# The folded rope weights and the cross attention's scores as 64x64 tiles of the TensorE array

**Profiler page.** The page is one execution under the profiler, slowest core; times in us unless marked ns, Lnnn a source line. Parts: engine busy times, 40 slices in busy tenths (PEclk is TensorE's granted clock), DMA queues, the critical chain, the costliest instruction groups (busy, mean ns, idle before and its releaser), DMA issues.

```text
span 933.6 us, 12240 instructions
## 1 busy us (share of the span) xinstructions
PE 879.8 (94%) x4304; PEld 680.2 (73%) x4304; DVE 672.5 (72%) x1422; ACT 279.8 (30%) x498; POOL 170.7 (18%) x134
## 2 busy tenths in 40 slices
PE   5999999998999999999988899999999999999994
PEld 4966677764786657866655778888888888888873
DVE  3576886898868897778968786656666666666557
ACT  4421143110432103311145432323232323233232
POOL 4025600345003451024612200000000000000021
PEclk9999999999999999999999999999999999999997
DMA  9310000000000100000040014010212011000001
GB/s 296 129 35 0 1 2 1 31 16 16 0 0 0 45 14 1 1 1 24 3 144 35 23 20 153 24 73 1 78 42 54 19 58 55 18 10 1 1 23 68
DMA packets 16611, 35.35 MB, mean 38 GB/s; under 512 B 5681, under 2 KB 6577, under 8 KB 16177
## 3 DMA queue, kind: packets, MB, share of 16 engines
q1 hardware_dynamic: 16560, 34.72, 10.9%
HBM read 30.07 MB, written 2.36 MB: 35 GB/s over the span
## 4 chain that ended last, share of the span: by engine, by line
PE 42%; DVE 6%; issue 2%; ACT 0%; POOL 0%; ACTq 0%; DVEq 0%
PE ps L240 13%; PE ps L242 13%; PE ps L241 13%; DVE small L252 1%; PE ps L1465 1%; DVE fst L465 1%; PE ps L1456 1%; DVE hc L503 0%; DVE x2T_all L489 0%; DVE small L258 0%; PE ps L1431 0%; DVE su L497 0%; DVE fsm L256 0%; DVE small L1079 0%; PE ps L1441 0%
## 5 line engine op out<-in xcount | busy, mean ns | idle before, releaser
L497 DVE TENSOR_TENSOR su<-sg,ps 128x512 f32<-128x512 f32 x96 | 66.0, 687 | 132.9 <-PE ps L242 131.7
L1024 DVE TENSOR_TENSOR prod<-ps,ropeq 128x512 f32<-128x512 f32 (+1 forms) x224 | 142.5, 683 | 14.1 <-PE ps L242 12.3
L732 POOL TENSOR_TENSOR roped<-prod 128x512 f32<-128x512 f32 x96 | 121.8, 1283 | 164.0 <-DVE prod L1024 163.6
L240 PE MATMUL ps<-y_hi,f_hi 128*128 128x512 f32 x384 | 150.1, 391 | 0.0
L242 PE MATMUL ps<-y_hi,f_lo 128*128 128x512 f32 x384 | 149.5, 389 | 0.0
L241 PE MATMUL ps<-y_lo,f_hi 128*128 128x512 f32 x384 | 149.4, 389 | 0.0
L367 ACT ACTIVATE sg<-ps 128x512 f32<-128x512 f32 x96 | 57.4, 598 | 262.7 <-PE ps L242 262.7
L1392 PE MATMUL ps<-roped,m_w 128*128 128x512 f32 x192 | 91.9, 604 | 9.7 <-POOL roped L732 7.0
L240 PE MATMUL ps<-xT_hi,a_hi 128*128 128x512 f32 x192 | 84.5, 440 | 2.8 <-DVE xT_lo L949 2.8
L242 PEld LDWEIGHTS ps<-y_hi,f_lo 128*128 128x128 f32 x384 | 72.1, 188 | 15.1
L241 PEld LDWEIGHTS ps<-y_lo,f_hi 128*128 128x128 f32 x384 | 72.1, 188 | 14.9
(11 more groups left out here) (157 smaller groups left out, 1399.2 us busy)
## 6 DMA issues: line engine op xcount, KB each, us to landing
cb<-routing SPq DMA_DIRECT2D x32, 256.0 KB
f_raw<-in_L_ffn_gate_up_proj SPq DMA_DIRECT2D x8, 768.0 KB, 5.2
f_raw<-in_L_ffn_down_proj SPq DMA_DIRECT2D x8, 384.0 KB, 6.0
xb<-in_x SPq DMA_DIRECT2D x4, 512.0 KB, 3.8
lq<-in_L_xattn_Wq SPq DMA_DIRECT2D x1, 2048.0 KB, 13.2
x2T_all<-in_L_xattn_Wo SPq DMA_DIRECT2D x1, 2048.0 KB, 12.2
x2T_all<-x2T SPq DMA_DIRECT2D x4, 512.0 KB, 3.4
out<-res SPq DMA_DIRECT2D x4, 512.0 KB, 2.6
```

Of the source, the lines that this page charges most:

```text
L240: pe.matmul(dst, l_hi, r_hi, start=first, stop=False, skip_group_check=check)
L497: dve.tensor_tensor(su[:, k % 2], sg[:, k % 2], bank(2 * (k % 2) + 1), ALU.mult).then_inc(s_su, 1)
L732: pool.tensor_tensor(roped[:, p % 2, k], prod[:, 2 * k], prod[:, 2 * k + 1], ALU.add)\
L1024: return dve.tensor_tensor(t64(prod[o, dst, :]), t64(ps[r, src, :]), ropeq[r, table, :].unsqueeze(1).broadcast_to((r.stop - r.start, SEQS, ...
```

**Old kernel.**

- time, median of 3 runs: 937.31 us (935.73 to 937.69)
- the profiled execution's own time: 935.39 us
- its span: 933.6 us
- PE (TensorE matmul) busy: 879.8 us, 94%
- PEld (TensorE weight load) busy: 680.2 us, 73%
- DVE (VectorE) busy: 672.5 us, 72%
- ACT (ScalarE) busy: 279.8 us, 30%
- POOL (GpSimd) busy: 170.7 us, 18%

**Computes.**

```python
q_hk = (hidden_q @ Wq.T).reshape(Bv, Sv, H, K)
q_big = jnp.einsum('bshk,hkq->bshq', q_hk, w_kc_q)            # 16 heads x 192
q_big = _apply_rope(q_big, sin_q[None, :, None, :], cos_q[None, :, None, :])
kv_r = _apply_rope(kv_c, sin_k[None], cos_k[None])            # 64 latent channels
q_r = jnp.einsum('bshq,hqr->bhsr', q_big, W_qr)
k_r = jnp.einsum('bld,hdr->bhlr', kv_r, W_kr)
scores = jnp.einsum('bhsr,bhlr->bhsl', q_r, k_r)
attn = jax.nn.softmax(scores, axis=-1)
ctx_c = jnp.einsum('bhsl,bld->bhsd', attn, kv_r)
```

**Modification.** Each head's 192 query channels are reordered at the host so that a pair's three chunks of 128 hold, in their upper and lower 64 rows, the same channels of the two heads. The third chunk now holds both rope partners of 32 channels; it is multiplied by two tables, and M gets a fourth block of 64 rows per head that takes the second product, so that GpSimd adds only two of three chunks. M is stored per head as four 64 x 64 blocks. `latent_q` then runs, for each of the four blocks, four matmuls of a 64 x 64 tile by 256 columns: two heads (rows of the array) by two halves of the tokens (columns of the array), into two PSUM banks. The scores run per pair as four 64 x 64 tiles by 64 columns. The rows of the two heads land in another order, which the output projection's weights follow. The raw weights are loaded without gaps to be zeroed, `fold_a` has two matmuls per step in place of three, and the routing logits and two x2 transposes use other banks and places in the order.

```diff
@@ -74,7 +74,7 @@
...
     a_lo = sb(att, "a_lo", [P, KC, PAIRS, 3 * P], F32R)
-    m_w = sb(att, "m_w", [P, PAIRS, 3 * P])
+    m_w = sb(att, "m_w", [P, PAIRS, 4 * DC])
     ropeq = sb(att, "ropeq", [P, 6, SEQ])
...
@@ -87,12 +87,12 @@
...
     u_w = sb(att, "u_w", [P, PAIRS, D])
-    roped = sb(att, "roped", [P, 2, 3, BT])
+    roped = sb(att, "roped", [P, 2, 4, BT])
     kv = sb(att, "kv", [P, SEQS, DC])
...
     bdT = sb(att, "bdT", [P, SEQS, P])
-    prod = sb(att, "prod", [P, 6, BT])
+    prod = sb(att, "prod", [P, 4, BT])
     x1 = sb(att, "x1", [P, TILES, D])
...
@@ -164,7 +165,9 @@
...
     KV_BANKS = (3, 5)
-    LOGITS = ps[:, 7, KC * P:KC * P + TILES * EXPERTS]
+    LOGITS = ps[:, 5, 0:TILES * EXPERTS]
+    m_bank = lambda g, h: 4 + (g + h) % 2
+    q_bank = lambda p, h: (6 if p < PAIRS - 1 else 2, 7)[h]
     LAST_LOGITS = ps[:, 4, 0:TILES * EXPERTS]
...
@@ -637,15 +640,8 @@
...
 
-        qr, kr = a["L0_xattn_W_qr"], a["L0_xattn_W_kr"]
-        sp.wait_ge(s_zero, 1)
-        for dst, src in (
-            (l_qr[0:64, :, 0, 0:96], qr[:, :, 0, 0:96]), (l_qr[0:64, :, 1, 0:96], qr[:, :, 0, 96:192]),
-            (l_qr[64:128, :, 0, 96:128], qr[:, :, 1, 0:32]), (l_qr[64:128, :, 1, 96:128], qr[:, :, 1, 96:128]),
-            (l_qr[64:128, :, 2, 0:64], qr[:, :, 1, 32:96]), (l_qr[64:128, :, 2, 64:128], qr[:, :, 1, 128:192]),
-            (r_kr[0:64, :, 0:64], kr[:, :, 0, :]), (r_kr[64:128, :, 64:128], kr[:, :, 1, :]),
-        ):
-            sp.dma_start(dst, src).then_inc(s_raw2, 16)
+        sp.dma_start(x2f[:, 0:2048], a["L0_xattn_W_qr"]).then_inc(s_raw2, 16)
+        sp.dma_start(x2f[:, 2048:2560], a["L0_xattn_W_kr"]).then_inc(s_raw2, 16)
         for dst, name in ((mask[:], "mask"), (ropek[:], "ropek"), (wp[:], "L0_attn_Wp")):
...
@@ -656,7 +652,7 @@
...
         sp.dma_start(alpha[:], a["L0_ffn_layer_alpha"].broadcast_to((P, 1))).then_inc(s_tables, 16)
-        sp.wait_ge(s_mps, PAIRS)
+        sp.wait_ge(s_mps, PAIRS // 2)
         sp.dma_start(raw_wo, a["L0_xattn_Wo"]).then_inc(s_raw3, 16)
...
@@ -691,10 +687,9 @@
...
     def _(pool):
-        pool.memset(x2f, 0.0).then_inc(s_zero, 1)
         pool.memset(bd[:, :, :], 0.0).then_inc(s_zero, 1)
         pool.wait_ge(s_const, 3 * 16)
-        pool.wait_ge(s_zero, 2)
+        pool.wait_ge(s_zero, 1)
         cosk = ropek[:, 0, :].unsqueeze(1).broadcast_to((P, SEQS, DC))
...
@@ -725,7 +720,7 @@
...
             for p in range(PAIRS):
-                for k in range(3):
+                for k in range(2):
                     pool.wait_ge(s_rp, 24 * b + 3 * p + k + 1)
...
@@ -795,9 +790,12 @@
...
             tanh(b, 1)
-            for p in range(PAIRS):
-                act.wait_ge(s_mps, p + 1)
-                act.activation(m_w[:, p, :], ps[:, 4 + p % 2, 0:384], ACT.Copy).then_inc(s_m, 1)
+            for g in range(PAIRS // 2):
+                act.wait_ge(s_mps, g + 1)
+                for h in range(2):
+                    act.activation(m_w[64 * h:64 * h + 64, 2 * g:2 * g + 2, :],
+                                   ps[64 * h:64 * h + 64, m_bank(g, h), :].rearrange("p (r n) -> p r n", r=2),
+                                   ACT.Copy).then_inc(s_m, 1)
             for i in range(2, 6):
...
@@ -818,15 +816,21 @@
...
             if later:
-                x2T_out(b - 1, 2, 6)
+                x2T_out(b - 1, 2, 5)
             else:
...
                 act.wait_ge(s_qr, 8 * b + p + 1)
-                act.activation(lq[:, p], bank(6 + p % 2), ACT.Copy).then_inc(s_lq, 1)
+                if p < PAIRS - 1:
+                    act.activation(lq[:, p].rearrange("p (h n) -> p h n", h=2), ps[:, 6:8, 0:256], ACT.Copy)\
+                        .then_inc(s_lq, 1)
+                else:
+                    act.activation(lq[:, p, 0:256], ps[:, q_bank(p, 0), 0:256], ACT.Copy)
+                    act.activation(lq[:, p, 256:512], ps[:, q_bank(p, 1), 0:256], ACT.Copy).then_inc(s_lq, 1)
                 if later and p == 0:
-                    x2T_out(b - 1, 3, 7)
+                    x2T_out(b - 1, 3, 2)
                     act.activation(x1[:], xn[:], ACT.Copy).then_inc(s_x1c, 1)
+                if later and p == 2:
                     act.wait_ge(s_lsub, b)
...
@@ -1020,10 +1024,9 @@
...
 
-        def times(dst, src, table, r=slice(0, P), o=slice(0, P)):
+        def times(dst, src, table):
             return dve.tensor_tensor(
-                t64(prod[o, dst, :]), t64(ps[r, src, :]),
-                ropeq[r, table, :].unsqueeze(1).broadcast_to((r.stop - r.start, SEQS, SEQ)), ALU.mult)
+                t64(dst), t64(bank(src)), ropeq[:, table, :].unsqueeze(1).broadcast_to((P, SEQS, SEQ)), ALU.mult)
 
...
@@ -1033,24 +1036,25 @@
...
                 for k in range(3):
-                    if p >= 1:
-                        dve.wait_ge(s_rope, 24 * b + 3 * p - 2 + k)
                     if k < 2:
+                        if p >= 1:
+                            dve.wait_ge(s_rope, 16 * b + 2 * p - 1 + k)
                         dve.wait_ge(s_q, 24 * b + 3 * p + 2)
-                        times(2 * k, f + k, 2 * k)
-                        times(2 * k + 1, f + 1 - k, 2 * k + 1).then_inc(s_rp, 1)
+                        times(prod[:, 2 * k], f + k, 2 * k)
+                        times(prod[:, 2 * k + 1], f + 1 - k, 2 * k + 1).then_inc(s_rp, 1)
                     else:
+                        if p >= 2:
+                            dve.wait_ge(s_qr, 8 * b + p - 1)
                         dve.wait_ge(s_q, 24 * b + 3 * p + 3)
-                        times(4, f + 2, 4)
-                        times(5, f + 2, 5, slice(64, 128), slice(0, 64))
-                        times(5, f + 2, 5, slice(0, 64), slice(64, 128)).then_inc(s_rp, 1)
+                        times(roped[:, p % 2, 2], f + 2, 4)
+                        times(roped[:, p % 2, 3], f + 2, 5).then_inc(s_rp, 1)
                 if later and p == 0:
                     norm2(b - 1, 3)
-                if later and p == 1:
+                if later and p == 2:
                     shift_logits(b - 1, LOGITS)
-                if later and 2 <= p < 5:
-                    route(b - 1, 2 * p - 4)
-                    route(b - 1, 2 * p - 3)
+                if later and 3 <= p < 6:
+                    route(b - 1, 2 * p - 6)
+                    route(b - 1, 2 * p - 5)
             own.restart()
...
@@ -1058,7 +1062,7 @@
...
             if t == 0:
-                dve.wait_ge(s_rope, 24 * b + 24)
+                dve.wait_ge(s_rope, 16 * b + 16)
             if t >= 2:
...
@@ -1290,13 +1294,17 @@
...
         def fold_m():
-            pe.wait_ge(s_raw2, 8 * 16)
-            for p in range(PAIRS):
-                if p >= 2:
-                    pe.wait_ge(s_m, p - 1)
-                for t in range(3):
-                    mm = pe.matmul(ps[:, 4 + p % 2, t * P:(t + 1) * P], l_qr[:, p, t, :], r_kr[:, p, :],
-                                   start=True, stop=True)
+            pe.wait_ge(s_raw2, 2 * 16)
+            for g in range(PAIRS // 2):
+                if g >= 2:
+                    pe.wait_ge(s_m, 2 * g - 2)
+                for p in (2 * g, 2 * g + 1):
+                    for k in range(4):
+                        for h in range(2):
+                            r = slice(64 * h, 64 * h + 64)
+                            o = (p % 2 * 4 + k) * DC
+                            mm = pe.matmul(ps[r, m_bank(g, h), o:o + DC], l_qr[r, p, k, :], r_kr[r, p, :],
+                                           start=True, stop=True)
                 mm.then_inc(s_mps, 1)
...
@@ -1308,13 +1316,11 @@
...
                 l = [raw_wq[:, 2 * p + h, kc * P:(kc + 1) * P] for h in range(2)]
-                w0 = raw_kcq[:, 2 * p, :].rearrange("p (g q) -> p g q", g=2)
-                w1 = raw_kcq[:, 2 * p + 1, :].rearrange("p (g q) -> p g q", g=2)
-                ab = o[:, 0:256].rearrange("p (g q) -> p g q", g=2)
-                pe.matmul(ab[:, :, 0:96], l[0], w0, start=True, stop=True)
-                pe.matmul(ab[:, :, 96:128], l[1], w1[:, :, 0:32], start=True, stop=True)
-                pe.matmul(o[:, 256:384].rearrange("p (g q) -> p g q", g=2), l[1], w1[:, :, 32:96],
-                          start=True, stop=True).then_inc(s_aps, 1)
+                for h in range(2):
+                    mm = pe.matmul(o.rearrange("p (k n) -> p k n", k=3)[:, :, 64 * h:64 * h + 64], l[h],
+                                   raw_kcq[:, 2 * p + h, :].rearrange("p (k n) -> p k n", k=3),
+                                   start=True, stop=True)
+                mm.then_inc(s_aps, 1)
 
...
@@ -1322,10 +1328,11 @@
...
                     pe.wait_ge(s_u, i - 1)
-                for p in (2 * i, 2 * i + 1):
+                for c in (2 * i, 2 * i + 1):
                     for h in range(2):
-                        mm = pe.matmul(ps[64 * h:64 * h + 64, 4 + i % 2, (p % 2) * D:(p % 2 + 1) * D],
-                                       raw_kv[:, 2 * p + h, :], raw_wo[:, 2 * p + h, :], start=True, stop=True)
```

(90 more changed lines are left out.)

**Estimate beforehand.** The prediction took TensorE to bound the kernel where the change acts, with VectorE close behind. Its terms, 23 + 3 - 2 + 2 - 1, summed to 25 us saved, giving 912 us, range 898 to 931.

**Effect.** New time over old: 0.968, so faster.

The changed kernel takes 907.14 us (906.47 to 907.85, 4 runs) against 937.0 us before; the ratio is 0.968, with a 95% interval of 0.9665 to 0.9693. The profiled execution took 906.57 us, its span is 904.8 us.

The account below looks back on a forecast made before the run.

Parts of the forecast that it names:

- the lighter VectorE and GpSimd: Pair stages: with less work on both engines, part of TensorE's 9.7 us wait before latent_q goes, an estimated 3 us saved.
- the routing: Routing work on VectorE: may take 2 us back from the saving.
- latent_q in 64 x 64 tiles: Pair stages: four tiles side by side, 1.85 us allowed against 2.58; saves 0.73 us per pair, 23 us over 32.
- Scores: Score matmuls: 64 instructions of a quarter of the work each, at 30 ns, put at no change from about 1.9 us.
- waiting for both banks: Ahead of the score matmuls: both banks must be free first, costing 1 us.
- The feared slow case: Neighbouring tiles' instructions follow at 70 ns: latent_q saves only 11 us, score matmuls cost more; about 965 us; slower 0.10.
- The start: Before the first chunk: fewer fold matmuls and no zeroing give 2 us.

**Why the total was right and two of its terms were not.**

The kernel went from 937.0 to 907.1 us, 29.9 us faster, where 912 us was forecast (898 to 931). The direction and the sum held. Of the sum's terms, two missed widely, one up and one down. The gain has two causes of about equal size: VectorE's seventh product per pair is gone (10.0 us when it alone was taken out of the kernel before), and latent_q runs in 64 x 64 tiles (10 us when this alone was put back in the changed kernel).

- **Main cause, first half: the seventh product.** The forecast gave the lighter VectorE and GpSimd together an estimated 3 us, less 2 us for the routing. Measured, leaving VectorE's seventh product out of the old kernel alone made it 10.0 us faster (927.3 us). All of it lies in the pair stages of blocks 2 to 4, 10.6 us by the stages' lengths, and none in block 1. The step that failed was to take TensorE, busy for 67.21 of 72 us in block 2's pair stage, as the limit of the whole stage and VectorE, busy for 61.87, as "close behind" it: that is an average. At the stage's end VectorE was the limit. It carries the routing and the next block's norm on top of the rope there, and the old trace shows 14 products back to back until 230.6 us, while TensorE waits for what is made of them: its last two latent_q took 8.56 us, against 5.75 in block 1, where VectorE has no routing. Moving the routing one pair later was no part of the gain: alone it made the old kernel slower (941.7 us). It and GpSimd's third addition were together worth about 1 us beside six products.

- **Main cause, second half: latent_q in 64 x 64 tiles.** The mechanism was as forecast, four tiles side by side, but mis-sized: 0.73 us saved per pair were forecast, and 0.45 us were measured (a pair's period went from 6.68 to 6.23 us). The 32 instructions start 59 ns apart, 1.88 us in all, where 1.7 had been worked out. The steps into the tiles and out of them are 0.32 and 0.34 us, 0.09 and 0.11 beyond the usual 0.23. For all of this 1.85 us had been allowed. With latent_q put back on the whole array the changed kernel took 917.8 us, so the tiles are worth 10 us of the time (12.4 us in the pair stages) and not 23. Waits between the blocks of M are not the reason: with a single wait ahead of them the spacing was the same 1.88 us and the time no better. The Trainium skill, in TensorEngine Tiling (Array Packing), Key Properties, says that changing the tiling mode drains TensorE. The longer steps, 0.2 us for a pair of them, fit that but don't show it: an empty instruction also stands ahead of the first tile, and in the kernel before the first chunk matmul of the pair stage is followed by a step of the same 0.34 us (58.98 to 59.32) though only whole-array matmuls stand ahead of it.

- **Scores.** The forecast was that 64 small instructions at 30 ns would take as long as 32 at 55 ns, and -1 us for waiting for both banks. They were faster than that. Timeline of the changed kernel, scores of the second tile, weight loads and matmuls, then the transposes behind the softmax:

```profile
112.98 1.02 PEld L1453 LDWEIGHTS ps<-bdT,lq 64*64 64x64 f32 x64 [0.35 <-issue]
112.98 1.16 PE L1453 MATMUL ps<-bdT,lq 64*64 64x64 f32 x64
...
114.44 0.66 PE L1462 MATMUL ps<-ident,prod 128*128 128x128 f32 x4 [0.30 <-DVE prod L1087]
...
116.00 0.66 PE L1462 MATMUL ps<-ident,prod 128*128 128x128 f32 x4 [0.90 <-DVE prod L1087]
```

64 loads in 1.02 us are 16 ns each, where 32 loads of two column tiles took 1.73 us, 54 ns each (timeline of the kernel before):

```profile
119.41 1.73 PEld L1431 LDWEIGHTS ps<-bdT,lq 128*64 128x64 f32 x32 [0.35 <-issue]
```

One load of a 64 x 64 tile lasts 135 ns, so the loads of different tiles overlap. The Trainium skill, in TensorEngine Tiling (Array Packing), Key Properties, states that different tiles can run weight loads and matmuls in parallel, and the trace agrees, with a load started every 16 ns. But what TensorE saved, 11.9 us, came through only in part: it now waits for VectorE's softmax ahead of the transposes, 0.30 and 0.90 us in these rows, and 5.0 us over the whole span, against 2.6 before. The four cross stages became 4.1 us shorter; with the old score shapes in the changed kernel they were 6.0 us longer. The last cross stage makes the difference: the kernel before had a granted clock of 0.92 there, the changed one 0.88. The feared slow case was 70 ns from one tile instruction to the next, and 965 us. These rows, with 16 ns, and the 59 ns in latent_q rule it out.

- **The start.** 2 us were forecast for fewer fold matmuls and no zeroing; the first chunk came 2.3 us earlier. This is no exact figure: the traces with the old start have it between 58.98 and 60.32 us, those with the new one between 56.14 and 57.56.

- **What took time back.** At the end of block 2's pair stage, where a loop over the blocks returns to its head, TensorE stands still for 2.9 us (2.6 in a second run of the same kernel). It is absent when either kind of tiles is put back, and this hides part of what the scores' shapes are worth: putting them back left the median unchanged (907.4 us). The forecast had no such term. The changed kernel executes 15074 instructions against 12240, and its trace has a packet of the instruction queue inside the pause, with the next matmul 1.63 us behind its end, in three traces alike; the kernels without the pause fetch nothing there. So it is a late fetch of instructions as far as timing can show it; no run changed the number of instructions alone.

By the stages' lengths the gain is made up of the product with 10.3 us, the tiles in latent_q with 12.4 (the pause is already taken off), GpSimd's addition with the rest of the pair stages with 1.1, the cross stages with 4.1 and the start with 2.3, less 1.3 in the expert stage. Together this is the 28.8 us between the spans, but for rounding. The expert stage, which the change leaves alone, lay between 416.8 and 419.5 us in the eight traces, so its 1.3 us can't be put down to the change. The errors of the two large terms, 10 and 11 us, had opposite signs; that the total came within 5 us of the forecast was luck.

**What to carry to other kernels.**

Read the second engine's load where its extra work falls, not over the stage: a run of its instructions back to back without idle time at a stage's end, with the first engine waiting behind it, says that it is the limit there, even at a lower busy share. Packing small float32 matmuls into 64 x 64 tiles paid here, with 59 ns from one instruction of 256 columns to the next. The whole array took 0.215 us for 256 columns (0.43 for 512), so four tiles side by side would ideally need 54. There came about 0.1 us more for each step into and out of the tiles, so the packed work should come in long runs. Where a chain on another engine follows, count on only part of what the matmuls save; in the cross stages here it was half, 6.0 of 11.9 us. When a change adds instructions to a loop's body, look at the loop's return for a pause of TensorE, and at the instruction queue for packets in the later rounds.

**What the hardware did that I had not expected.**

Four interleaved 64 x 64 tiles took weight loads every 16 ns, against 54 ns for two 128 x 64 tiles: the step per instruction fell more than threefold, not by half. A VectorE product on 64 rows took as long as one on 128 (688 against 681 ns). And TensorE paused for 2.3 to 2.9 us once per execution at the loop's return, in all three traces of kernels with about 15,000 instructions and in none of those with 14,016 or fewer. In these three the second round of the loop fetched 9 packets of instructions again, where four kernels without the pause fetched none. After the pause the granted clock was 0.91 in the following 20 us, where it was 1.00 from 220 to 240 us in the kernel before.
